# Small products two images behind the transforms, and a new order of the table and weight loads

**Profile.** How to read it: one execution, slowest core, us unless ns; L and a number is a source line. 1 busy time by engine, 2 the same in 40 slices (tenths; PEclk the granted TensorE clock), 3 DMA queues, 4 the chain that set the end, 5 groups by cost and what they waited for, 6 DMA issues and landing times.

```text
span 152.4 us, 5759 instructions
## 1 busy us (share of the span) xinstructions
PE 130.7 (86%) x2574; PEld 79.9 (52%) x2574; DVE 62.1 (41%) x127; ACT 36.4 (24%) x85; POOL 39.4 (26%) x21
## 2 busy tenths in 40 slices
PE   6956588999897999998894999999999999999500
PEld 5513234545452545456572978667486674855200
DVE  1033754464543464646249012343532534344400
ACT  3000410202020111111229212533434233333200
POOL 8999000407364364644800000000000000000000
PEclk9999999999999999999999999999999999999975
DMA  4999999999999998000000000159999999999997
GB/s 128 345 360 260 370 352 348 363 380 353 392 350 360 352 344 265 10 4 4 0 6 0 4 4 4 60 198 336 308 344 305 317 331 325 337 313 341 342 341 238
DMA packets 34438, 37.31 MB, mean 245 GB/s; under 512 B 800, under 2 KB 33824, under 8 KB 34416
## 3 DMA queue, kind: packets, MB, share of 16 engines
q1 hardware_dynamic: 34272, 36.90, 73.9%
q10 hardware_dynamic: 144, 0.07, 0.3%
HBM read 20.19 MB, written 16.78 MB: 243 GB/s over the span
## 4 chain that ended last, share of the span: by engine, by line
PE 61%; DMA 17%; SPq 10%; ACT 3%; DVE 1%; issue 1%; DVEq 0%
PE ps L559 19%; DMA x_ring<-x 17%; PE ps L373 10%; PE ps L538 8%; PE ps L517 7%; PE ps L390 4%; PE ps L361 3%; PE ps L495 3%; SPq L334 3%; ACT mixin L615 3%; SPq L315 2%; SPq L322 2%; PE ps L426 2%; SPq L325 2%; PE ps L413 2%; PE ps L445 1%
## 5 line engine op out<-in xcount | busy, mean ns | idle before, releaser
L373 PE MATMUL ps<-x_ring,k_wide 64*64 64x512 f32 x256 | 31.3, 604 | 7.5 <-DMA x_ring<-x 7.5
L718 DVE STREAM_TRANSPOSE y_sb<-ps 128x1024 f32<-128x1024 f32 x16 | 20.0, 1250 | 31.0 <-PE ps L373 31.0
L559 PE MATMUL ps<-cols,k_wide 128*64 128x330 f32 (+1 forms) x192 | 30.2, 464 | 0.0
L559 PEld LDWEIGHTS ps<-cols,k_wide 128*64 128x64 f32 x192 | 13.2, 136 | 12.7 <-issue 4.7
L373 PEld LDWEIGHTS ps<-x_ring,k_wide 64*64 64x64 f32 x256 | 8.3, 134 | 21.9 <-issue 11.8
L590 DVE COPY rows<-ps 128x330 f32<-128x330 f32 (+1 forms) x24 | 12.6, 525 | 13.3 <-PE ps L559 12.7
L871 POOL TENSOR_TENSOR spread<-parts,k_wide 128x960 f32<-128x960 f32 (+2 forms) x6 | 10.1, 1690 | 23.1 <-ACT parts L642 23.1
L361 PE MATMUL ps<-idle 128*128 128x256 f32 x46 | 14.4, 463 | 1.3 <-DVE idle L709 1.2
L590 ACT COPY rows<-ps 128x330 f32<-128x330 f32 (+1 forms) x24 | 11.1, 463 | 17.7 <-PE ps L559 16.6
L390 PE MATMUL ps<-y_sb,k_wide 64*64 64x96 f32 x512 | 14.2, 248 | 0.0
L538 PEld LDWEIGHTS ps<-k_wide,modes 64*64 64x64 f32 x384 | 11.8, 134 | 3.9 <-issue 3.9
(11 more groups left out here) (60 smaller groups left out, 96.4 us busy)
## 6 DMA issues: line engine op xcount, KB each, us to landing
x_ring<-x SPq DMA_DIRECT2D x16, 1024.0 KB, 12.0
out<-rows SPq DMA_DIRECT2D x16, 640.0 KB, 4.9
out<-rows SPq DMA_DIRECT2D x8, 768.0 KB, 6.4
w_sb<-mix_w SPq DMA_DIRECT2D x2, 960.0 KB, 12.8
k_wide<-wide SPq DMA_DIRECT2D x1, 528.0 KB, 12.0
k_tab<-narrow SPq DMA_DIRECT2D x1, 361.2 KB, 10.5
k_wide<-wide SPq DMA_DIRECT2D x1, 321.0 KB, 12.0
k_wide<-wide SPq DMA_DIRECT2D x1, 128.0 KB, 5.5
```

Source lines behind the costliest of these rows:

```text
L373: last = nc.tensor.matmul(ps[64 * t:64 * t + 64, 2 * g + e, :], k_wide[rows_in, O_LT + 64 * r:O_LT + 64 * r + 64], x_ring[rows_in, u, 8 * ...
L559: last = nc.tensor.matmul(ps[64 * g:64 * g + 64, B_F[k % 3], 0:nt * NW], const(O_LH + s * H + r * H // 2, (1, H // 2)), cols[:, u, 6 * g:6 ...
L718: nc.vector.transpose(view(y_sb[:, g, 0, 0, 0:1], (1, 1024)), view(ps[:, 2 * g, 0:1], (1, 1024))).then_inc(y_out, 1)
```

**Old kernel.**

| what | before |
|---|---|
| median of 3 runs (lowest to highest) | 156.43 us (155.69 to 159.31) |
| profiled execution, time / span | 154.22 us / 152.4 us |
| TensorE busy, share of the span | 130.7 us, 86% |
| VectorE, ScalarE, GpSimd busy | 62.1, 36.4, 39.4 us |
| read from and written to memory | 20.19 MB, 16.78 MB |
| rate of the transfers, slices 2 to 16 of 40 (3.8 us each) | 260 to 392 GB/s |
| granted TensorE clock, mean | 0.982 |

**Computes.**

```python
# layer 0: taps from the means
lf = tanh(batchnorm(x.mean(axis=(2, 3)) @ conv_w.T)).reshape(N, G, 1, 9, 1)
low = sum(patches(x) * lf, axis=3)
x = (low * (inside_all + 1) - inside_all * gap) * lamb_l + x * (lamb_h + 1)
# layer 1: spectral mixing
x_ht = dht_2d(x)
out_ht[:, :, :20, :20] = compl_mul2d(x_ht[:, :, :20, :20], w1)
y = gaussian_smoothing_4d(dht_2d(out_ht) / (H * W))
return y * mask
```

**Change tried.**

`spec` gets a third buffer. In the loop over images, `logits`, `coefficients` and `products` stand one image later than before, and `edge_sums` and `mode_sums` too. Behind the last transform stand now the sums of image 5, both rounds of image 6 and 7, and four more fill products (`keep_busy`). The table `k_tab` is loaded in two parts, the large one behind the first half of image 2, and `O_BT:O_TW` behind image 2; the two halves of the weights and the last table come behind all images.

```diff
-        spec = sb("spec", [128, 2, SLOTS, 32])
+        spec = sb("spec", [128, 3, SLOTS, 32])
...
             load(0, 1)
+            sp.dma_start(k_tab[:, P_OWN:], narrow[:, P_OWN:]).then_inc(filter_in, 16)
+            sp.dma_start(conv_sb[:, :], conv_wt).then_inc(filter_in, 16)
             load(1, 0)
-            sp.dma_start(k_tab[:, :], narrow).then_inc(filter_in, 16)
-            sp.dma_start(conv_sb[:, :], conv_wt).then_inc(filter_in, 16)
             load(1, 1)
+            load(2, 0)
+            sp.dma_start(k_tab[:, P_TAB:P_OWN], narrow[:, P_TAB:P_OWN]).then_inc(table_in, 16)
+            load(2, 1)
             sp.dma_start(k_wide[:, O_BT:O_TW], wide[:, O_BT:O_TW]).then_inc(sums_in, 16)
-            load(2, 0)
-            load(2, 1)
             part = S * Q * MODES // 2
             for n in range(3, N):
                 for g in range(2):
                     load(n, g)
-                if n < 5:
-                    cut = slice((n - 3) * part, (n - 2) * part)
-                    sp.dma_start(w_sb[:, cut, :], mix_w[:, cut, :]).then_inc(weights_in[n - 3], 16)
-                if n == 5:
-                    sp.dma_start(k_wide[:, O_TW:], wide[:, O_TW:]).then_inc(rest_in, 16)
+            for i in range(2):
+                cut = slice(i * part, (i + 1) * part)
+                sp.dma_start(w_sb[:, cut, :], mix_w[:, cut, :]).then_inc(weights_in[i], 16)
+            sp.dma_start(k_wide[:, O_TW:], wide[:, O_TW:]).then_inc(rest_in, 16)
...
                 if n > 0:
-                    pe.wait_ge(parts_done, n)
+                    pe.wait_ge(parts_done, min(n, N - 2))
...
+                if n == 0:
+                    pe.wait_ge(table_in, 16)
                 pe.wait_ge(kb_done, n + 1)
...
                 pe.wait_ge(edges_out, n + 1)
+                if n >= N - 2:
+                    pe.wait_ge(lf_done, N)
+                if n > 0:
+                    pe.wait_ge(parts_done, n)
...
                 stage1(n, 0)
+                if n > 2:
+                    edge_sums(n - 3)
+                if n > 0:
+                    stage2(n - 1, 1)
+                if n > 2:
+                    mode_sums(n - 3)
+                stage1(n, 1)
                 if n > 1:
-                    edge_sums(n - 2)
-                if n > 0:
-                    stage2(n - 1, 1)
+                    logits(n - 2)
+                stage2(n, 0)
                 if n > 1:
-                    mode_sums(n - 2)
-                stage1(n, 1)
-                if n > 0:
-                    logits(n - 1)
-                stage2(n, 0)
-                if n > 0:
-                    coefficients(n - 1)
+                    coefficients(n - 2)
             stage2(N - 1, 1)
+            edge_sums(N - 3)
+            mode_sums(N - 3)
+            logits(N - 2)
+            keep_busy(2)
+            coefficients(N - 2)
+            logits(N - 1)
+            keep_busy(4)
             edge_sums(N - 2)
+            coefficients(N - 1)
             mode_sums(N - 2)
-            logits(N - 1)
-            keep_busy(2)
-            coefficients(N - 1)
             keep_busy(3)
             edge_sums(N - 1)
             mode_sums(N - 1)
...
-            for n in range(N):
+            for n in range(N - 1):
                 if n > 0:
                     keep_basis(n - 1)
                     keep_parts(n - 1)
                 filters(n)
-            keep_basis(N - 1)
-            keep_parts(N - 1)
+            filters(N - 1)
+            for n in (N - 2, N - 1):
+                keep_basis(n)
+                keep_parts(n)
...
                 turn_rows(n, 1)
-                products(n - 1)
+                if n > 1:
+                    products(n - 2)
             turn_columns(N - 1)
+            products(N - 2)
             products(N - 1)
```

More of the change, by code:

```diff
@@ L271, in hartley_conv_kernel @@
         ps = ctx.enter_context(nc.psum_tensor("ps", [128, 8, 512], fp32))
-        tables_in, turn_in, filter_in, sums_in, rest_in = map(
-            sem, ("tables_in", "turn_in", "filter_in", "sums_in", "rest_in"))
+        tables_in, turn_in, filter_in, table_in, sums_in, rest_in = map(
+            sem, ("tables_in", "turn_in", "filter_in", "table_in", "sums_in", "rest_in"))
         weights_in = [sem(f"weights_in{i}") for i in range(2)]
@@ L402, in logits @@
                 if n > 0:
-                    pe.wait_ge(parts_done, n)
+                    pe.wait_ge(parts_done, min(n, N - 2))
                 nc.tensor.matmul(ps[0:FILTERS, B_SMALL, AT_LOGIT:AT_LOGIT + 1], conv_sb[:, :],
-                                 spec[0:C, n % 2, DC_SLOT, 0:1], start=True, stop=True).then_inc(logit_done, 1)
+                                 spec[0:C, n % 3, DC_SLOT, 0:1], start=True, stop=True).then_inc(logit_done, 1)
             def coefficients(n):
+                if n == 0:
+                    pe.wait_ge(table_in, 16)
                 pe.wait_ge(kb_done, n + 1)
@@ L463, in _ @@
                 stage1(n, 0)
-                if n > 1:
-                    edge_sums(n - 2)
+                if n > 2:
+                    edge_sums(n - 3)
                 if n > 0:
                     stage2(n - 1, 1)
+                if n > 2:
+                    mode_sums(n - 3)
+                stage1(n, 1)
                 if n > 1:
-                    mode_sums(n - 2)
-                stage1(n, 1)
-                if n > 0:
-                    logits(n - 1)
+                    logits(n - 2)
                 stage2(n, 0)
-                if n > 0:
-                    coefficients(n - 1)
+                if n > 1:
+                    coefficients(n - 2)
             stage2(N - 1, 1)
+            edge_sums(N - 3)
[5 more added lines that the diff above has]
+            keep_busy(4)
             edge_sums(N - 2)
+            coefficients(N - 1)
             mode_sums(N - 2)
-            logits(N - 1)
-            keep_busy(2)
-            coefficients(N - 1)
             keep_busy(3)
@@ L723, in turn_columns @@
                 dve.wait_ge(s2_done, 2 * n + 2)
-                if n > 1:
-                    dve.wait_ge(prod_done, n - 1)
-                nc.vector.transpose(view(spec[:, n % 2, 0, 0:1], (1, SLOTS * 32)),
+                if n > 2:
+                    dve.wait_ge(prod_done, n - 2)
+                nc.vector.transpose(view(spec[:, n % 3, 0, 0:1], (1, SLOTS * 32)),
                                     view(ps[:, B_Z, 0:1], (16, SLOTS), (512, 2), (1, 16))).then_inc(spec_out, 1)
             def products(n):
-                u = n % 2
+                u, v = n % 2, n % 3
                 dve.wait_ge(coef_done, n + 1)
@@ L737, in products @@
                     dve.wait_ge(cleared, 1)
-                tt(edges[:, 0:3, 0:LANES + 2], view(spec[:, u, EDGE, 0:1], (0, 3), (1, LANES + 2)),
+                tt(edges[:, 0:3, 0:LANES + 2], view(spec[:, v, EDGE, 0:1], (0, 3), (1, LANES + 2)),
                    view(ps[:, B_COEF, MAIN:MAIN + 1], (1, 3), (0, LANES + 2)), ALU.mult)
                 tt(view(edges[:, 3, 0:1], (32, 3), (EDGE, 2), (1, EDGE)),
-                   view(spec[:, u, 0, LANES:LANES + 1], (0, 3), (1, 2), (32, EDGE)),
+                   view(spec[:, v, 0, LANES:LANES + 1], (0, 3), (1, 2), (32, EDGE)),
                    view(ps[:, B_COEF, MAIN + 3:MAIN + 4], (1, 3), (3, 2), (0, EDGE)), ALU.mult).then_inc(edge_done, 1)
@@ L749, in products @@
                     dve.wait_ge(sums_done, n - 1)
-                tt(prod[:, u, :, :], spec[:, u, 0:EDGE, 0:LANES],
+                tt(prod[:, u, :, :], spec[:, v, 0:EDGE, 0:LANES],
                    view(ps[:, B_COEF, 0:1], (LANES, EDGE), (1, LANES)), ALU.mult).then_inc(prod_done, 1)
```

**Forecast.** TensorE was taken to end last from image 5 on. 156.4 us less 3.1 us in the transforms plus 4.2 us of tail is 157.5 us, taken as 157.2 us since image 3 might start earlier; range 155.0 to 159.4 us.

**Effect.** Run time went up by 1.4%.

The changed kernel takes 157.54 us (median of 10 runs, 156.67 to 159.48) against 155.56 us for the kernel before (median of 10 runs, 154.47 to 159.31): a ratio of 1.0136, 95% interval 1.0091 to 1.0181, so 1.4 to 2.8 us slower.

The account below looks back on a forecast made before the run.

Parts of the forecast that it names:

- The direction: Whole kernel: 157.2 us against 156.4 us; slower by over 2% 0.13, within 2% 0.79, faster by over 2% 0.08.
- a gain in the transforms: Transforms: with two weight loads moved behind the images, image 7 begins at about 59.2 instead of 62.29 us, gaining 3.1 us.
- a larger loss in the tail: Behind the last transform: one more image's small products and four fill products, less closed gaps, add 4.2 us.
- bytes over rate and 7.43 us for each image: Transforms: loads at about 345 GB/s let image 3 start at about 29.5 us; images then follow at 7.43 us each.
- no gap from there on: Transforms: from image 5's stage 1 TensorE runs without a gap, 7.43 us for each image, as in the trace before.
- its last spread step: Tail: GpSimd's last spread step ends at about the same time as the last sums; mixing and the inverse stay unchanged.
- The clock: Rival in the experiments: TensorE's clock drops, about 1.6 us at image 3 and 1.9 us in mixing, cause the loss; no chance given.

**Why the prediction was right.**

The forecast was 157.2 us, 0.8 us slower than the 156.43 us then known of the kernel before, most likely within 2%; measured were 157.54 us and a ratio of 1.0136 to the kernel before (interval 1.0091 to 1.0181). The direction and the two main terms, a gain in the transforms and a larger loss in the tail, held. That the time itself came out within 0.4 us is in part luck: the kernel before, run beside it, took 155.56 us, so the change cost 2.0 us, more than twice the 0.8 us forecast.

**The main cause of the outcome is the longer tail.** From the start of image 7 to the adding of the last image the kernel before took 16.11 us and the changed kernel 19.93 us, 3.82 us more; the forecast had 4.2 us. The 19.93 us were 19.95 us in each of two variants of the changed kernel as well, one with the loads in their old order and one with more fill ahead of the mixing. With only the small products moved and the loads left as they were, the kernel was 1.6 to 4.6 us slower than before (ratio 1.0199, 1.0106 to 1.0293); with only the weight loads moved it took 1.0018 times as long (0.9963 to 1.0074). Of the 3.82 us, 1.90 us are one image's small products and 1.92 us the four added fill products (products on idle data that keep TensorE busy); the rest of the tail takes as long as before. Without these four the kernel took 156.84 us, ratio 1.0060 (1.0012 to 1.0108): about 1.1 us came back and not 1.92 us, as TensorE then waits for VectorE's turned edges.

**What the small products leave in the front they cost in the tail.** TensorE has the same work in both kernels, the fill aside. One image's small products, which take about 2.0 us among the transforms, are only put off. What can make the kernel faster is less waiting, and the sum of TensorE's waits for images hardly moved: 7.5 us before, 7.3 us in the changed kernel's trace near the median. The two waits at images 4 and 5 (0.47 and 1.04 us) fell away, but up to image 3 the waits grew from 5.95 to 7.31 us, as one image's work fewer stands there and TensorE waits for the images all the same.

**The step that was mis-sized is the transforms' gain: 3.1 us forecast, 2.06 us in the trace of an execution near the median.** Image 3 began at 29.34 us (forecast 29.5) and image 5 at 44.20 us (forecast 44.4), so bytes over rate and 7.43 us for each image gave the right starts. Then TensorE stopped for 1.06 us at image 5 while no wait was open, and image 7 began at 60.23 us, not 59.2 us. This pause is the whole difference. The forecast of "no gap from there on" came from the trace of before, where there is none at that place. With the weight loads alone moved, image 5 began 1.29 us earlier than before, the pause was 1.66 us, and image 7 began 1.05 us later than before, so that part gained nothing.

**The sum.** 3.82 - 2.06 = 1.76 us later at the adding of the last image, inside the measured 1.4 to 2.8 us. In two other executions the transforms gained nothing: image 7 began at 62.68 us in one, and at 62.77 us in the variant with more fill ahead of the mixing. There the granted clock was at half for some microseconds at images 2, 3 or 5.

**GpSimd** was said to end its last spread step about when the last sums do, and it did: it ended at 80.13 us and ScalarE's copy of those sums at 80.06 us. So VectorE's adding now waits for GpSimd, where in the kernel before it waits for ScalarE's copy.

**The clock is not the cause.** In the executions with a mean granted clock of 0.982 or more the changed kernel took 156.67 to 157.37 us (four of them) and the kernel before, among those run with the experiments, 154.28 to 155.24 us (six of them): the difference of about 2 us stays where the clock hardly fell. The medians over all executions lie 0.6 us (changed) and 0.7 us (before) above the medians of these, so the clock's drops lengthen both kernels alike. The mixing took 4.70 us at the full clock in the trace of before and 6.32 and 6.64 us in the two of the changed kernel, at 0.73 and 0.74 of it. With only the loads moved it was 6.32 us too, behind a tail of 16.12 us as before. With TensorE kept busy up to the mixing in both kernels, both had the full clock there and the changed one was still slower, 1.0195 against 1.0007 of before. The fill did not make the kernel before faster.

What stays open is the cause of the pause at image 5. The traces point to the supply of instructions (next section but one), but no run changed that alone.

**What to carry to other kernels.**

Where an engine waits for input in the front, work that is deferred from there gives little time back; it returns at the end, where nothing covers it, so count the work behind the last input before moving a stage one image later. A load moved off an engine's path is worth at most the sum of the waits it removes up to where the engine becomes the limit (1.5 us here, and a pause of 1.66 us took that back), not its own duration (some 5.7 us for these weights at 345 GB/s). A fill product on the last chain costs what exceeds the round trip that it hides: without 1.92 us of fill the next sums started 1.13 us earlier, so it hid 0.8 us.

**What the runs showed of the hardware.**

```profile
q1 hardware_dynamic: 335, 0.34, 107.4%
q8 instruction: 1, 0.02, 7.0%
```

One such packet passes while the loads fill the engines, from 49.52 to 50.65 us, and TensorE's pause of 1.06 us ends at 52.17 us, 1.52 us behind it. In all seven traces with a pause near this place it ends 1.42 to 1.52 us behind the end of such a packet, and it stands at the same place of TensorE's program: behind 722 products where the small products are one image behind, behind 720 where they are two. In the trace of the kernel before the packet came earlier, from 46.91 to 48.02 us, and there was no pause. The short pauses in the mixing (0.33, 0.50 and 0.21 us, in three traces) fit as well: they come 755 to 757 products and six packets later, and end 1.25 to 1.46 us behind a packet. So a packet serves about 126 products. In the transforms 150 products take 7.43 us, so 126 take an estimated 6.2 us, while under the loads the packets around this place came 6.7 to 6.9 us apart in the changed kernel's trace near the median: by this estimate TensorE, once it no longer waits for images, uses up instructions faster than they arrive. The pauses near this place were 0 and 0.20 us in two traces with the tail and the loads of before, 1.66 us with the weight loads alone moved, 0.67 us with the small products alone moved, and 0.94, 1.06, 1.13 and 1.29 us in four with both. That the packet came too late rests on these times: no run changed it alone. The Trainium skill, "Runtime: NRT & Kernel Launch", section on instruction fetch mechanics, says that instructions come in blocks of 16 KiB over a DMA queue of the engine's own and that crossing a block is mostly hidden; the block size agrees with these packets (0.33 MB in 20), while a pause of up to 1.66 us in a straight run of products is not hidden, if it is one.

The granted clock fell to its lower level (0.54 to 0.56 granted over the half images that were slow throughout, so 1.2 of 2.4 GHz) in the transforms behind waits for an image of 1.92, 2.20 and 2.75 us, and once behind the pause of 1.29 us; all of these in kernels with the small products two images behind, three of five traces. The length of the wait alone does not decide: other traces show 1.98, 2.05 and 2.28 us of waiting for an image with the clock up. A half image then took 2.62 to 3.58 us instead of 1.95 us.
